# A recurrent mixer and a channel mixer on one core: half of a tile's transposition moved from VectorE and DMAs to TensorE, with new orders of work

### What is the reference?

```python
x = x + _layernorm(_L0_attn_ref(_layernorm(x), A, Wb, bb, Wc, bc, Wd, bd, Wdelta, bdelta))
x = x + _layernorm(_L0_ffn_ref(_layernorm(x), W_r, W_k, W_v, mu_r, mu_k))

# _L0_attn_ref: a scan over the rows of a batch, 128 hidden channels
delta = softplus(x @ Wdelta + bdelta)
A_bar_log = delta * -softplus(A)
B_bar = delta * (x @ Wb + bb)
A_log_cum = clip(cumsum(A_bar_log, axis=1), -20.0, 20.0)      # shifted by one row: starts at 0
h = exp(A_log_cum) * cumsum(B_bar * exp(-A_log_cum_shifted), axis=1)
out = h @ Wc + bc + x @ Wd + bd

# _L0_ffn_ref: mixes each row with the row before it
xr = mu_r * x + (1 - mu_r) * x_prev
xk = mu_k * x + (1 - mu_k) * x_prev
out = sigmoid(xr @ W_r.T) * (square(relu(xk @ W_k.T)) @ W_v.T)
```

### Which lines change?

`t2(t, 0)` and `t2(t, 1)` turn the first two blocks of x1n of tiles 1 to 14 on TensorE, between `r_product(u, 3)` and `v_product(u, 0)`, into the banks of z and b; ScalarE copies them into `x1T`. VectorE turns only blocks 2 and 3 in one instruction, and 16 DMAs of 32 KB move them. SyncE issues them ahead of the load of x. The orders of ScalarE and VectorE in the loop body are laid out anew; in VectorE's the four `mix_lo_part(u, 1, ...)` come ahead of the first `att_sum`, and the four `xT_lo_block` ahead of `gate(u, 2)`.

```diff
 Q = 32
 QUADS = P // Q
 MOVED = 16 * QUADS * QUADS
+HALF = TB // 2
 EPS = 1e-5
 CLIP = 20.0
 SOFTPLUS_MAX = 30.0
...
 
             return not isinstance(t, int) or 1 <= t < NT - 1
 
+        def t2_blocks(t):
+
+            return 0 if isinstance(t, int) and t == 0 else 2 * t + 2
+
         def after(t, n):
 
             return not isinstance(t, int) or t >= n
...
 
         def move_x1T(eng, engine, t, gs):
 
-            engine.wait_ge(x1n_turned, 2 * t)
-            turned = x1n[:, :, :].rearrange("p b (c k) -> p (b c) k", c=CH)
-            moved = x1T[:, :, :, :].rearrange("p b c k -> p (b c) k")
+            engine.wait_ge(x1n_turned, t)
+            turned = x1n[:, HALF:, :].rearrange("p b (c k) -> p (b c) k", c=CH)
+            moved = x1T[:, HALF:, :, :].rearrange("p b c k -> p (b c) k")
             for g in gs:
                 for q in range(QUADS):
                     eng.dma_start(moved[q * Q:(q + 1) * Q, :, g * Q:(g + 1) * Q],
...
             def step(t, par, j):
                 store(t, par, j)
                 move_xT(t + 1)
+                move_all_x1T(t)
                 if not (isinstance(t, int) and t >= NT - 2):
                     load(t, par, j)
-                move_all_x1T(t)
 
             def last():
                 store(NT - 1, 1, NT // 2 - 1)
...
                 if isinstance(t, int) and t == 0:
                     pe.wait_ge(s_wlo[0], 1)
                 pe.wait_ge(xlo_done, 4 * t + 4)
+                if after(t, 2):
+                    pe.wait_ge(evac_done, 2 * t + 1)
                 if after(t, 1):
                     pe.wait_ge(delta_done, t)
                 three(z_bank[:, :], [(wdelta_hi[:, c, :], wdelta_lo[:, c, :], xT_hi[:, c, :], xT_lo[:, c, :])
...
             def proj_b(t):
                 if isinstance(t, int) and t == 0:
                     pe.wait_ge(s_wlo[1], 1)
+                if after(t, 2):
+                    pe.wait_ge(evac_done, 2 * t + 2)
                 if after(t, 1):
                     pe.wait_ge(bbar_done, t)
                 three(b_bank[:, :], [(wb_hi[:, c, :], wb_lo[:, c, :], xT_hi[:, c, :], xT_lo[:, c, :])
...
             def t2(t, tb):
                 pe.wait_ge(x1n_done, 4 * t + tb + 1)
                 if tb >= 2:
-                    pe.wait_ge(evac_done, 4 * (t > 0) + tb - 1)
+                    pe.wait_ge(evac_done, t2_blocks(t) + tb - 1)
                 elif isinstance(t, int) and t == 0:
                     pe.wait_ge(xlo_done, 7 + tb)
                 else:
...
                 r_product(0, 2)
                 r_product(0, 3)
                 v_product(0, 0)
+                t2(1, 0)
+                t2(1, 1)
                 v_product(0, 1)
                 v_product(0, 2)
                 v_product(0, 3)
...
                 r_product(u, 1)
                 r_product(u, 2)
                 r_product(u, 3)
+                t2(t, 0)
+                t2(t, 1)
                 v_product(u, 0)
                 v_product(u, 1)
                 v_product(u, 2)
...
                 normalise(x1n[:, tb, :], x1[:, par, tb, :], 2, tb).then_inc(x1n_done, 1)
 
             def x1T_block(t, tb):
-                act.wait_ge(t2_ready, 4 * (t > 0) + tb + 1)
+                if tb == 0 and after(t, 1):
+                    act.wait_ge(mixf_done, 8 * t)
+                act.wait_ge(t2_ready, t2_blocks(t) + tb + 1)
                 nc.scalar.copy(x1T[:, tb, :, :],
                                t2_bank(t, tb)[:, :].rearrange("p (c k) -> p c k", c=CH)).then_inc(evac_done, 1)
 
...
                 elif c == 0:
                     if isinstance(u, int) and u == 0:
                         act.wait_ge(s_const, CONSTANTS)
+                    act.wait_ge(evac_done, t2_blocks(u) + (2 if turned_by_dma(u) else TB))
                     if turned_by_dma(u):
                         act.wait_ge(s_x1T, MOVED * u)
-                    else:
-                        act.wait_ge(evac_done, 4 if u == 0 else 8)
                     if after(u, 1):
                         act.wait_ge(mixr_split, 4 * u)
                 nc.scalar.mul(mixf[:, c, 1:].rearrange("p (b k) -> p b k", b=TB), x1T[:, :, c, :],
...
                 x1n_block(1, 1, 1)
                 x1n_block(1, 1, 2)
                 x1n_block(1, 1, 3)
+                x1T_block(1, 0)
+                x1T_block(1, 1)
                 xT_hi_block(2, 0)
                 sigmoid(0, 3)
                 xT_hi_block(2, 1)
...
                 u = t - 1
                 scale_prev(u, 1, 0)
                 load_exp_log()
-                scale_prev(u, 1, 1)
                 u4_block(t - 2, 2)
                 u4_block(t - 2, 3)
                 softplus_exp_log(t)
+                k_relu(u, 0)
+                scale_prev(u, 1, 1)
                 scale_prev(u, 1, 2)
-                scale_prev(u, 1, 3)
-                k_relu(u, 0)
                 k_hi(u, 0)
                 k_square(u, 0)
+                k_relu(u, 1)
+                decay(t)
+                k_hi(u, 1)
                 xn_block(t + 1, 1 - par, 0)
+                k_square(u, 1)
                 xn_block(t + 1, 1 - par, 1)
-                k_relu(u, 1)
-                k_hi(u, 1)
-                decay(t)
                 xn_block(t + 1, 1 - par, 2)
+                xn_block(t + 1, 1 - par, 3)
                 k_relu(u, 2)
-                k_square(u, 1)
-                xn_block(t + 1, 1 - par, 3)
+                scale_prev(u, 1, 3)
                 k_relu(u, 3)
                 mix_round(u, 1, 0)
                 k_hi(u, 2)
                 mix_round(u, 1, 1)
+                k_hi(u, 3)
                 mix_round(u, 1, 2)
                 mix_round(u, 1, 3)
+                k_square(u, 2)
                 sigmoid(u, 0)
-                k_hi(u, 3)
                 sigmoid(u, 1)
-                k_square(u, 2)
+                k_square(u, 3)
                 xT_hi_block(t + 1, 0)
+                xT_hi_block(t + 1, 1)
                 x1n_block(t, par, 0)
-                k_square(u, 3)
                 x1n_block(t, par, 1)
                 x1n_block(t, par, 2)
                 x1n_block(t, par, 3)
-                xT_hi_block(t + 1, 1)
+                x1T_block(t, 0)
                 xT_hi_block(t + 1, 2)
                 sigmoid(u, 2)
+                xT_hi_block(t + 1, 3)
+                x1T_block(t, 1)
                 sigmoid(u, 3)
-                xT_hi_block(t + 1, 3)
                 u4_block(u, 0)
                 u4_block(u, 1)
                 scale_prev(t, 0, 0)
                 scale_prev(t, 0, 1)
                 scale_prev(t, 0, 2)
+                scale_prev(t, 0, 3)
                 mix_round(t, 0, 0)
-                scale_prev(t, 0, 3)
                 mix_round(t, 0, 1)
                 mix_round(t, 0, 2)
                 mix_round(t, 0, 3)
...
                 xn_all = xn[:, :, :].rearrange("p b d -> p (b d)")
                 v.transpose(xn_all, xn_all).then_inc(xn_turned, 1)
 
-            def turn_x1n(t, half):
-                dve.wait_ge(x1n_done, 4 * t + 2 * half + 2)
-                blocks = x1n[:, 2 * half:2 * half + 2, :].rearrange("p b d -> p (b d)")
+            def turn_x1n(t):
+                dve.wait_ge(x1n_done, 4 * t + TB)
+                blocks = x1n[:, HALF:, :].rearrange("p b d -> p (b d)")
                 v.transpose(blocks, blocks).then_inc(x1n_turned, 1)
 
             def xT_lo_block(t, tb):
...
                 mix_col0(1, 1, 0)
                 k_lo(0, 2)
                 k_lo(0, 3)
-                turn_x1n(1, 0)
-                turn_x1n(1, 1)
+                turn_x1n(1)
                 gate(0, 0)
                 xT_lo_block(2, 0)
                 gate(0, 1)
...
 
             def step(t, par, j):
                 u = t - 1
+                ln1_stats(t + 1, 1 - par, j + par, 0)
                 softplus_clamp(t)
-                ln1_stats(t + 1, 1 - par, j + par, 0)
                 ln1_stats(t + 1, 1 - par, j + par, 1)
+                mix_col0(u, 1 - par, 1)
                 ln1_stats(t + 1, 1 - par, j + par, 2)
+                decay_sum(t, par)
                 ln1_stats(t + 1, 1 - par, j + par, 3)
-                decay_sum(t, par)
-                mix_col0(u, 1 - par, 1)
                 decay_steps(t)
+                mix(u, 1, 0)
+                input_term(t)
+                mix(u, 1, 1)
+                recurrence(t, par)
                 k_lo(u, 0)
-                input_term(t)
-                mix(u, 1, 0)
-                mix(u, 1, 1)
+                k_lo(u, 1)
                 mix(u, 1, 2)
-                recurrence(t, par)
+                state_split(t, par)
+                turn_xn(t + 1)
+                mix_lo_part(u, 1, 0)
                 mix(u, 1, 3)
-                state_split(t, par)
-                k_lo(u, 1)
-                turn_xn(t + 1)
+                mix_lo_part(u, 1, 1)
+                mix_lo_part(u, 1, 2)
+                mix_lo_part(u, 1, 3)
                 att_sum(t, par, j, 0)
-                mix_lo_part(u, 1, 0)
```

(18 more changed lines are left out.)

### What did one profiled run look like?

The page is one execution under the profiler, slowest core; times in us unless marked ns, Lnnn a source line. Parts: engine busy times, 40 slices in busy tenths (PEclk is TensorE's granted clock), DMA queues, the critical chain, the costliest instruction groups (busy, mean ns, idle before and its releaser), DMA issues.

```text
span 909.5 us, 12174 instructions
## 1 busy us (share of the span) xinstructions
PE 870.9 (96%) x3712; PEld 690.5 (76%) x3712; DVE 760.3 (84%) x1411; ACT 543.2 (60%) x871; POOL 284.9 (31%) x486
## 2 busy tenths in 40 slices
PE   4999999999999999999999999999999999999996
PEld 3778777778777787877878777787877877778885
DVE  5998797987979879797987979879798887978673
ACT  4487554846557484564856548474565855648552
POOL 3544314134131333224134131332224233241214
PEclk9999999999999999999999999999999999999999
DMA  9014334153342524335143441524325143331002
GB/s 334 1 48 93 46 86 101 46 101 66 64 92 58 106 67 91 47 76 106 49 95 54 82 92 53 106 72 74 65 71 106 54 92 47 83 57 47 1 1 92
DMA packets 254999, 68.74 MB, mean 76 GB/s; under 512 B 237440, under 2 KB 237440, under 8 KB 254464
## 3 DMA queue, kind: packets, MB, share of 16 engines
q1 hardware_dynamic: 254976, 68.46, 33.6%
HBM read 22.29 MB, written 16.78 MB: 43 GB/s over the span
## 4 chain that ended last, share of the span: by engine, by line
PE 26%; DVE 26%; ACT 13%; SPq 12%; issue 9%; DVEq 7%; POOL 3%; DMA 3%; ACTq 0%; POOLq 0%
SPq L191 12%; DVEq L851 7%; PE kr L284 4%; PE kr L285 4%; PE kr L286 4%; PE av L284 4%; PE av L286 4%; DVE x L974 4%; PE av L285 4%; ACT mix_hi L588 3%; ACT mixf L583 3%; DVE x L963 3%; DMA x1T<-x1n 3%; DVE mixf L947 2%; DVE mix_lo L951 2%
## 5 line engine op out<-in xcount | busy, mean ns | idle before, releaser
L1319 POOL TENSOR_TENSOR smalls<-smalls 128x2 f32<-128x2 f32 (+2 forms) x118 | 45.5, 386 | 436.0 <-DVE smalls L852 435.7
L947 DVE SCALAR_TENSOR_TENSOR mixf<-x1T,vecs,mixf 128x512 f32<-128x512 f32 x128 | 90.3, 746 | 57.5 <-ACT mixf L583 57.4
L850 DVE BATCH_NORM_STATS2 smalls<-x 128x6 f32<-128x512 f32 x192 | 129.5, 674 | 4.4 <-DMA x<-in_x_dram 4.3
L583 ACT ACTIVATE mixf<-x1T,smalls 128x512 f32<-128x512 f32 x128 | 87.0, 718 | 59.6 <-DMA x1T<-x1n 59.3
L1372 POOL TENSOR_TENSOR x<-x,sig 128x512 f32<-128x512 f32 x60 | 76.7, 1300 | 142.0 <-ACT sig L529 142.0
L284 PE MATMUL kr<-wr_hi,mix_hi 128*128 128x512 f32 x240 | 96.1, 401 | 14.1 <-DVE mix_lo L951 14.1
L1321 POOL TENSOR_TENSOR smalls<-smalls 128x2 f32<-128x2 f32 (+2 forms) x118 | 103.7, 879 | 9.2
L284 PE MATMUL kr<-mix_hi,wk_hi 128*128 128x512 f32 x256 | 102.3, 400 | 2.2 <-issue 1.2
L284 PE MATMUL av<-wv_hi,ka_hi 128*128 128x512 f32 x256 | 102.5, 400 | 0.3
L284 PE MATMUL av<-wd_hi,xT_hi 128*128 128x512 f32 x256 | 101.2, 395 | 0.0
L285 PE MATMUL kr<-mix_lo,wk_hi 128*128 128x512 f32 x256 | 101.1, 395 | 0.0
(11 more groups left out here) (130 smaller groups left out, 1898.6 us busy)
## 6 DMA issues: line engine op xcount, KB each, us to landing
x<-in_x_dram SPq DMA_DIRECT2D x15, 1024.0 KB, 5.4
out_dram<-x SPq DMA_DIRECT2D x15, 1024.0 KB, 4.3
xTs<-xn SPq DMA_DIRECT2D x224, 64.0 KB, 2.3
x1T<-x1n SPq DMA_DIRECT2D x224, 64.0 KB, 2.3
x<-in_x_dram SPq DMA_DIRECT2D x4, 256.0 KB, 4.3
x<-in_w_d_dram SPq DMA_DIRECT2D x1, 1024.0 KB, 9.3
x<-in_w_k_dram SPq DMA_DIRECT2D x1, 1024.0 KB, 11.3
xTs<-in_w_v_dram SPq DMA_DIRECT2D x1, 1024.0 KB, 13.5
```

The costliest lines, as they stand in the source:

```text
L583: nc.scalar.mul(mixf[:, c, 1:].rearrange("p (b k) -> p b k", b=TB), x1T[:, :, c, :], (nmu_r if for_r else nmu_k)[:, c:c + 1]).then_inc(pre ...
L850: v.bn_stats(stats[:, kind, tb % 2, :], in_ap).then_inc(bn[kind], 1)
L947: v.scalar_tensor_tensor(mixed, x1T[:, :, c, :], mu, mixed, ALU.mult, ALU.add).then_inc(mixf_done, 1)
```

### How fast was the old version?

| | before |
|---|---|
| time, median of 3 | 911.21 us (910.06 to 911.8) |
| the profiled execution's own time / its span | 911.25 us / 909.5 us |
| TensorE matmul busy | 870.9 us, 96% |
| VectorE busy | 760.3 us, 84% |
| ScalarE busy | 543.2 us, 60% |
| GpSimd busy | 284.9 us, 31% |
| TensorE idle ahead of `r_product` matmuls, released by VectorE's `mix_lo` (L951) | 14.1 us |
| ScalarE idle ahead of `scale_prev` (L583), released by the DMAs x1T<-x1n | 59.3 us |
| DMAs x1T<-x1n | 224, 64.0 KB each, 2.3 us from issue to landing |

### Did it help?

Change in run time: +0.6%.

| | before | after |
|---|---|---|
| time, median | 911.21 us (910.06 to 911.8) | 916.42 us (915.65 to 917.43) |
| ratio, 95% interval | 1 | 1.006 (1.0045 to 1.0075) |
| span of the profiled execution (its own time) | 909.5 us (911.25) | 913.5 us (916.42) |
| TensorE matmul busy | 870.9 us | 882.7 us |
| VectorE busy | 760.3 us | 760.9 us |

The kernel became 0.6% slower. The last row is read from the starts of the same VectorE instruction (`cum<-bb`) in bodies that lie nine apart: (721.25 - 228.23) / 9 before and (725.72 - 229.66) / 9 after. Thirteen bodies of 0.34 us more are 4.4 of the 5.2 us.

The account below looks back on a forecast made before the run. The prediction took TensorE, 96% busy, as the bound: 911.2 + 12.3 (transposes) - 18 (hole ahead of `r_product`) - 2 (shorter wait at `v_product`) = 903.5, given as 904 us for new small waits, range 900 to 911.

Parts of the forecast that it names:

- TensorE sets the end.: Whole kernel: TensorE, busy 96% of the span at full clock, sets the time, with one hole per loop body.
- The 1.24 us of turning: VectorE, per tile: the change takes away 1.24 us of turning x1n, part of what should start its work earlier.
- the four `mix_lo` parts: VectorE's order: placed ahead of the first `att_sum`, the last part should be ready before TensorE asks.
- The DMAs: Ahead of the k mixture: half the bytes gone, so mixture and VectorE's work behind it begin up to 3 us earlier.
- the way to the slower side: Half-size DMAs issue as slowly; TensorE's hole moves between r and v: about 915 us; slower by over 0.2%: chance 0.13.
- The transposes: TensorE: eight more per tile cost 0.88 us, 12.3 us over 14 tiles, all on the path.
- The hole ahead of `r_product`: TensorE waits there for the last `mix_lo` part, about 1.4 us per body; closing in 13 bodies saves 18 us.
- The sum: Whole kernel: 911.2 + 12.3 - 18 - 2 = 903.5 us, given as 904 to allow for new small waits.

### Why was the prediction wrong?

The main cause of the slowdown: the new order of VectorE puts `mix_col0` of the r mixture, a product and a copy of 128 x 4 elements, at the moment at which GpSimd adds y, and the two end only when GpSimd's 1.3 us instructions end. They take 1.5 us more per body, 19.6 us in the execution, on a chain that already set the length of a body. With that line alone moved back behind `decay_sum` the changed kernel took 901.5 us in place of 916.4; with GpSimd's additions cut to 8 of 512 columns and the order left alone it took 898.9 us; and the kernel before with the line moved forward took 930.0 us in place of 910.5. The Trainium skill, in "SBUF — State Buffer", section "Who interferes with whom", says that a VectorE instruction with two SBUF inputs contends with a GpSimd instruction that reads SBUF, and that `copy` can enter a mode that contends too, the later one blocking until the first ends. The trace agrees: the product ended at 498.35 and the copy at 499.61 where GpSimd's additions ended at about 498.3 and at 499.57, and the batch norm statistics at 496.94, with one input, kept their 0.68 us beside the first addition. No run shows which mode the copy was in.

- **"TensorE sets the end."** The prediction took TensorE, 96% busy, for the engine that sets the time, and its hole of 1.4 us per body for time to be won. This step failed for the kernel before. TensorE has 26% of the chain that ended last there, and its hole of 1.4 us per body was the slack of an engine that follows. The bound was a cycle: from the start of the k mixture through VectorE's work of a body to the end of the turning of x1n (41.9 us), then issue and landing of 16 DMAs up to the start of the next mixture (13.0 us), 54.8 us together. ScalarE's 4.16 us and VectorE's 3.4 us of waiting for the DMAs, in every body, were signs of it. The 1.24 us of turning that the change took off VectorE per tile added nothing to this cycle: it was done while VectorE had to wait for the last block of x1n. Lengthening only VectorE's part by 19.8 us made the kernel before 19.5 us slower.
- **The new orders.** The prediction read them for what they bring forward (the four `mix_lo` parts) and counted nothing against them. This is the term that turned the sign: no line of the sum held the cost of a tiny instruction in another place. With the transposition as before, the orders alone took 921.8 us, and 905.9 us with the one line moved back.
- **The DMAs.** The prediction had the k mixture begin up to 3 us earlier. It counted on half the bytes, and named as the way to the slower side that halves take as long to issue; that is what happened. 16 DMAs of 32 KB took 10.4 to 10.5 us to issue, 0.65 us each, against 10.7 us for 64 KB. From the end of the turning to the next k mixture the gain was 0.4 us a body, 12.6 in place of 13.0 us. With 8 of the 16 left out the changed kernel took 899.9 us. The consequence named with it, a gap on TensorE between `r_product` and `v_product`, was there as well, 0.6 to 0.7 us ahead of the transposes; but it was again slack, and gone with the one line moved back and all 16 DMAs in place (901.5 us). That the price named for this way, about 915 us, lies near the measured 916.4 is luck: it adds the transposes' 12.3 us to a TensorE taken for the bound, less 8 us without a source, and without the transposes the kernel was slower still.
- **The transposes.** Forecast at 0.88 us per tile; with the line moved back the timeline of one body shows 0.91 us and a matmul 0.11 us late, 1.02 us together. They are on the path once TensorE is the bound (94% of the chain there), and were not in the changed kernel as measured: with the old transposition back in their place it was slower, 921.8 against 916.4 us.
- **The hole ahead of `r_product`** closed, as forecast, and gave nothing by itself, because the cycle, 55.1 us a body, was longer than what TensorE needs.
- **The sum** of 904 us describes the kernel without the collision, which took 901.5 us: a body of 53.95 us in place of 54.78, set by TensorE (94% of the chain). So its prices for TensorE's own work were nearly right; they count only once the cycle is shorter than that work.

### What carries over to other kernels?

A hole on the busiest engine that ends on another engine's result can be slack: follow the chain once around a loop body before giving the hole a price. When an order is laid out anew, ask of every moved instruction, the tiny ones too, what GpSimd does at that moment. When DMAs are halved in size and not in number, count the issues.

### What did the runs show of the hardware?

- A VectorE product of 128 x 4 with both inputs in SBUF took up to 1.29 us in place of 0.15, and a copy of 128 x 4 took 1.22 us in place of 0.17, while GpSimd ran f32 additions of 128 x 512 from SBUF. With the line moved forward in the kernel before, all seven products that started within 0.01 us of an addition kept 0.13 us, and the six that started about 0.04 us behind it took 1.28 to 1.29 us. With additions of 128 x 8 (0.20 us) both kept their short times.
- The issue of a DMA between SBUF tiles from SyncE's queue, in runs of 128 bytes, took 0.65 us from one to the next at 32 KB and 0.67 us at 64 KB. The Trainium skill, in "DMA: Bandwidth & Descriptors", section "Issuing engines are not separate DMA queues", calls the sequencer's time to initiate a DMA "usually small relative to the DMA itself"; here one issue took 0.65 us against 2.0 us from issue to landing, but sixteen in a row took 10.4 us.
